# Causal attention with small heads: full-height score-row products, one head per bank, and value products for two steps at a time

### Which function is being tuned?

```python
B, S, E = x.shape                      # 4, 1024, 128; HEADS = 16, HEAD_DIM = 8
q = shape_heads(x @ Wq.T)
k = shape_heads(x @ Wk.T)
v = shape_heads(x @ Wv.T)
q = q * cos + rotate_half(q) * sin
k = k * cos + rotate_half(k) * sin
scores = jnp.einsum('bhqd,bhkd->bhqk', q, k) * HEAD_DIM ** (-0.5)
causal = jnp.triu(jnp.ones((S, S), dtype=bool), k=1)
scores = jnp.where(causal, -jnp.inf, scores)
attn = jax.nn.softmax(scores, axis=-1)
out = jnp.einsum('bhqk,bhkd->bhqd', attn, v)
out = out.transpose(0, 2, 1, 3).reshape(B, S, E)
return out @ Wo.T
```

### What was edited?

The 64-row layout of the operands goes: all four heads of a group now lie on the same rows, 72 rows of products, padding, and the three rows of the maximum at 96 to 98. A group's operands take 6 DMAs in place of 16, and its maximum rows 3 in place of 6. The score rows are computed one head and one bank (512 columns) at a time, over 96 rows, into three banks in turn; VectorE takes 576 maxima of 128x512 in place of 288 of 128x1024. The transposed scores come in pairs of heads into two tiles of two banks, and ScalarE takes one exponential per pair. TensorE's order in a step becomes: a pair of scores, two banks of score rows, a pair of scores, one bank of score rows; the values follow every second step, for two steps. The probabilities have four buffers in place of three, the row maxima run 19 steps ahead, and the transposed maxima land in the second score tile in place of a score-row tile.

```diff
     body(B // 2 - 1, True)
 
 
-
-
-
-LOADS = [(0, 0, 0, 3), (24, 1, 0, 3), (48, 2, 0, 2), (64, 2, 2, 3)], [(64, 0, 0, 3), (88, 1, 0, 3), (112, 2, 0, 2), (56, 2, 2, 3)]
-PADS = slice(72, P), slice(0, 56)
-MAX_ROW = 96, 0
-
-
 def load_operands(sp, io, keep, b, g):
 
     rows = slice(32 * g, 32 * g + 32)
-    for half, loads in enumerate(LOADS):
-        heads = slice(2 * half, 2 * half + 2)
-        for at, i, j0, j1 in loads:
-            for dst, src, parts in ((keep["Q4"], io["q_parts"], slice(i, i + 1)), (keep["K4"], io["k_parts"], slice(j0, j1))):
-                src = src[parts, bass.ds(b, 1), rows, :].rearrange("j b (d h) s -> d (j b) h s", h=GH)[:, :, heads, :]
-                src = src.rearrange("d j h s -> d j (h s)").broadcast_to([HD, j1 - j0, 2 * S])
-                sp.dma_start(dst[at:at + HD * (j1 - j0), g, heads, :].rearrange("p h s -> p (h s)"), src
-                             ).then_inc(keep["operands_loaded"][g], 16)
-
-
-OPS = 16 * 16
+    for i in range(3):
+        for dst, src, parts in ((keep["Q4"], io["q_parts"], [i, i, i]), (keep["K4"], io["k_parts"], [0, 1, 2])):
+            src = src[parts[0]:parts[0] + 1] if parts[0] == parts[2] else src
+            src = src[:, bass.ds(b, 1), rows, :].rearrange("j b (d h) s -> d (j b) (h s)", h=GH).broadcast_to([HD, 3, GH * S])
+            sp.dma_start(dst[24 * i:24 * i + 24, g, :, :].rearrange("p h s -> p (h s)"), src
+                         ).then_inc(keep["operands_loaded"][g], 16)
+
+
+OPS = 6 * 16
 
 
 def project_heads(nc, io, keep):
...
@@ -363,8 +351,8 @@
 
 STEPS = [(0, kb) for kb in range(4)] + [(1, kb) for kb in range(8)]
 NS = len(STEPS)
-ST_LEAD, MAX_LEAD = 2, 20
-TURN = 6
+ST_LEAD, MAX_LEAD = 2, 19
+TURN = 8
 
 
 
@@ -373,16 +361,8 @@
 DIAGONALS = [([(0, 0, 1), (3, 3, 1), (2, 2, 1), (1, 1, 1)], 12, 16), ([(4 + j, 4 + j, 1) for j in range(4)], 4, 16)]
 MAX_BANKS = (DIAGONALS + [([(4 + j, 0, 4)], 16 * j, 1) for j in range(4)]
              + [([(4 + j, 4, j), (4 - j, 0, 4 - j)], 16 * j + 8 - j, 1) for j in range(1, 4)])
-NPAIRS = 2 * len(MAX_BANKS)
-
-
-def max_pairs(step):
-
-
-    return [3 * (step // 2) + 2] if step % 2 else [3 * (step // 2), 3 * (step // 2) + 1]
-
-
-assert NPAIRS == sum(len(max_pairs(s)) for s in range(NS)) and MAX_LEAD % 2 == 0
+NBANKS = GH * len(MAX_BANKS)
+assert NBANKS == 3 * NS
 
 
 def span(step):
...
@@ -415,7 +395,7 @@
     NB = G * NS
     with ExitStack() as ctx:
         m = Scope(nc, ctx, "p2_")
-        PT = m.sb("probs", [P, 3, GH, 512])
+        PT = m.sb("probs", [P, 4, GH, 512])
         rowmax = m.sb("rowmax", [P, 2, GH, TB])
         slots = m.sb("block_max", [P, 2, GH, 4, 2, 8])
         negmax = m.sb("negmax", [GH * TB, P])
@@ -423,10 +403,10 @@
         max_parts = m.sb("max_parts", [GH * TB, 3, P], BF16)
         o_sb = m.sb("o_sb", [P, 2, 512])
         sums, inv_sums = (m.sb(n, [2 * H * 2, S // 2]) for n in ("sums", "inv_sums"))
-        st = [m.ps(f"st{i}", [P, 512]) for i in range(3)]
-        sq = [m.ps(f"sq{i}", [P, 2, 512]) for i in range(2)]
+        st = [m.ps(f"st{i}", [P, 2, 512]) for i in range(2)]
+        sq = [m.ps(f"sq{i}", [P, 512]) for i in range(3)]
         o_ps = m.ps("o_ps", [P, 512])
-        mt = sq[1][0:GH * TB, 0, 0:P]
+        mt = st[1][0:GH * TB, 1, 0:P]
 
         s_ops = keep["operands_loaded"]
         s_st, s_exp = m.sem("scores_ready"), m.sem("exps_done")
@@ -458,10 +438,8 @@
 
                 sp.wait_ge(s_sp, 5 * n + 10)
                 for i in range(3):
-                    for half, row in enumerate(MAX_ROW):
-                        heads = slice(2 * half, 2 * half + 2)
-                        sp.dma_start(Q4[row + i:row + i + 1, buf, heads, :].rearrange("a h (t q) -> a (h t) q", q=P),
-                                     max_parts[2 * TB * half:2 * TB * (half + 1), i, :]).then_inc(s_row, 16)
+                    sp.dma_start(Q4[96 + i:97 + i, buf, :, :].rearrange("a h (t q) -> a (h t) q", q=P),
+                                 max_parts[:, i, :]).then_inc(s_row, 16)
 
             def store_o(b, g, c):
...
@@ -496,52 +474,52 @@
 
         @block.tensor
         def _(pe):
-            def scores(b, i, h, last=False):
+            def scores(b, i, hp, last=False):
 
                 if last and i >= NB:
                     return
+                final = last and i // NS == G - 1
                 g, s = i // NS % G, i % NS
                 b = b + i // NB
                 c, kb = STEPS[s]
                 q0, w = span(s)
-                if s == 0 and h == 0:
-                    pe.wait_ge(s_row, 96 * (b * G + g + 1))
-                u = GH * ((b * G + g) * NS + s) + h
+                if s == 0 and hp == 0:
+                    pe.wait_ge(s_row, 48 * (b * G + g + 1))
+                u = 2 * ((b * G + g) * NS + s) + hp
                 pe.wait_ge(s_exp, u + 1)
-                pe.matmul(st[(GH * s + h) % 3][:, 0:w], K4[:, g, h, kb * P:(kb + 1) * P], Q4[:, g, h, q0:q0 + w],
-                          start=True, stop=True).then_inc(s_st, 1)
-
-            def maxima(b, i, last=False, turned=None):
+                if s == TURN and hp == 1 and not final:
+                    pe.wait_ge(s_neg, b * G + g + 3)
+                for h in (0, 1):
+                    mm = pe.matmul(st[hp][:, h, 0:w], K4[:, g, 2 * hp + h, kb * P:(kb + 1) * P],
+                                   Q4[:, g, 2 * hp + h, q0:q0 + w], start=True, stop=True)
+                mm.then_inc(s_st, 1)
+
+            def maxima(b, i, j, last=False):
 
                 if last and i >= NB:
                     return
-                g = i // NS % G
+                g, u = i // NS % G, 3 * (i % NS) + j
                 b = b + i // NB
-                for k, u in enumerate(max_pairs(i % NS)):
-                    if u == 0:
-                        pe.wait_ge(s_ops[g], OPS * (b + 1))
-                    h, bank = u // len(MAX_BANKS), sq[u % 2]
-                    runs, _, _ = MAX_BANKS[u % len(MAX_BANKS)]
-                    diagonal = u % len(MAX_BANKS) < len(DIAGONALS)
-                    if k == 0 and turned is not None:
-                        pe.wait_ge(s_neg, turned + 1)
-                    pe.wait_ge(s_max, NPAIRS * (b * G + g) + u + 1)
-                    if diagonal:
-                        for half in range(2):
-                            pe.matmul(bank[:, half, :].rearrange("p (k c) -> p k c", c=P), ident_bf[:, :],
-                                      tri[:, :].unsqueeze(1).broadcast_to([P, 4, P]), start=True, stop=False)
-                    at = 0
-                    for r, (qb, kb, w) in enumerate(runs):
-                        for half in range(2):
-                            rows = slice(64 * half, 64 * half + 64)
-                            mm = pe.matmul(bank[:, half, at * P:(at + w) * P], Q4[rows, g, 2 * half + h, qb * P:(qb + 1) * P],
-                                           K4[rows, g, 2 * half + h, kb * P:(kb + w) * P],
-                                           start=(r == 0 and not diagonal), stop=(r == len(runs) - 1))
-                        at += w
-                    mm.then_inc(s_sq, 1)
+                if u == 0:
+                    pe.wait_ge(s_ops[g], OPS * (b + 1))
+                h, bank = u // len(MAX_BANKS), sq[j]
+                runs, _, _ = MAX_BANKS[u % len(MAX_BANKS)]
+                diagonal = u % len(MAX_BANKS) < len(DIAGONALS)
+                pe.wait_ge(s_max, NBANKS * (b * G + g) + u + 1)
+                if diagonal:
+                    pe.matmul(bank[:, :].rearrange("p (k c) -> p k c", c=P), ident_bf[:, :],
+                              tri[:, :].unsqueeze(1).broadcast_to([P, 4, P]), start=True, stop=False)
+                at = 0
+                for r, (qb, kb, w) in enumerate(runs):
+                    mm = pe.matmul(bank[:, at * P:(at + w) * P], Q4[0:96, g, h, qb * P:(qb + 1) * P],
+                                   K4[0:96, g, h, kb * P:(kb + w) * P], start=(r == 0 and not diagonal),
+                                   stop=(r == len(runs) - 1))
+                    at += w
+                mm.then_inc(s_sq, 1)
 
             def transpose_max(n, par):
                 pe.wait_ge(s_cmb, 3 * (n + 1))
+                pe.wait_ge(s_neg, n + 1)
                 pe.matmul(mt, rowmax[:, par, :, :].rearrange("p h t -> p (h t)"), ident[:, :],
                           is_transpose=True, start=True, stop=True).then_inc(s_mt, 1)
 
@@ -557,42 +535,42 @@
                 if kb >= 4 * c:
                     pe.wait_ge(s_diag, TB * n + kb + 1)
                 else:
-                    pe.wait_ge(s_exp, GH * (n * NS + s) + GH + 3)
+                    pe.wait_ge(s_exp, 2 * (n * NS + s) + 4)
                 for j in range(GH):
                     mm = pe.matmul(o_ps[32 * j:32 * j + 32, q0 - c * 512:512], Vone[:, g % 2, kb, j, :],
-                                   PT[:, s % 3, j, 0:w], start=(kb == 0), stop=(kb == 4 * c + 3))
+                                   PT[:, s % 4, j, 0:w], start=(kb == 0), stop=(kb == 4 * c + 3))
```

(107 more changed lines are left out.)

### What does the profiler show before the change?

One profiled execution on the slowest core, in us unless ns is written; L12 is line 12 of the kernel. 1 busy time (PEld: TensorE's weight loads), 2 busy tenths in 40 slices (PEclk: granted clock), 3 DMA queues, 4 the chain that ended last, 5 costly groups with the idle time before them and its releaser, 6 DMA issues. The chain is left out here.

```text
span 1301.9 us, 22236 instructions
## 1 busy us (share of the span) xinstructions
PE 899.0 (69%) x5995; PEld 482.3 (37%) x6043; DVE 813.7 (63%) x1809; ACT 651.2 (50%) x1357; POOL 271.0 (21%) x348
## 2 busy tenths in 40 slices
PE   5536899899989999987133039932577999824990
PEld 3311222222222222222133039931335676622880
DVE  6649577667767777760586114438628999787127
ACT  2320677666756776777011015521357999721441
POOL 3450222222212222222143630035000000022001
PEclk9775899999999999999565569975787999956995
DMA  9332021211121211000812112221040000000002
GB/s 227 125 119 88 13 65 60 66 45 61 62 67 40 65 58 54 22 18 29 243 51 61 60 46 59 60 55 41 0 151 11 15 14 12 1 2 0 1 1 65
DMA packets 55227, 72.76 MB, mean 56 GB/s; under 512 B 9953, under 2 KB 38241, under 8 KB 54497
## 3 DMA queue, kind: packets, MB, share of 16 engines
q1 hardware_dynamic: 53088, 67.45, 16.8%
q0 software_dynamic: 2048, 4.20, 1.1%
HBM read 41.08 MB, written 24.38 MB: 50 GB/s over the span
## 5 line engine op out<-in xcount | busy, mean ns | idle before, releaser
L610 DVE TENSOR_REDUCE p_block_max<-p_sq 128x8 f32<-128x1024 f32 x288 | 340.2, 1220 | 139.6 <-PE p_sq L537 139.6
L644 ACT ACTIVATE p_probs<-p_st 128x512 f32<-128x512 f32 (+3 forms) x768 | 324.9, 502 | 133.9 <-PE p_st L511 101.8
L511 PE MATMUL p_st<-q_operands,k_operands 128*128 128x512 bf16 (+3 forms) x721 | 189.1, 332 | 36.0 <-DMA q_operands<-p_max_parts 15.0
L562 PE MATMUL p_o_ps<-p_probs,v_with_ones 128*32 128x512 f32 (+3 forms) x1536 | 166.7, 507 | 2.8 <-issue 2.8
L511 PEld LDWEIGHTS p_st<-q_operands,k_operands 128*128 128x128 bf16 x768 | 61.5, 97 | 223.9 <-ACT p_probs L644 168.3
L705 POOL TENSOR_SCALAR_AFFINE_SELECT p_probs<-p_probs 128x512 f32<-128x512 f32 x128 | 81.2, 634 | 177.7 <-ACT p_probs L644 173.9
L537 PE MATMUL p_sq<-k_operands,q_operands 64*128 64x128 bf16 (+3 forms) x1152 | 109.9, 290 | 11.3 <-DVE p_block_max L610 10.5
L1171 ACT ACTIVATE p_hT<-p_h_ps,ln_b 128x128 f32<-128x128 f32 x160 | 45.6, 368 | 108.3 <-PE p_h_ps L1131 108.3
L1464 PE MATMUL p_y_ps<-VP,p_pT 128*128 (+1 forms) x512 | 67.7, 287 | 10.4 <-ACT p_pT L1508 4.9
L1464 PEld LDWEIGHTS p_y_ps<-VP,p_pT 128*128 128x128 f32 x512 | 61.7, 197 | 33.7 <-ACT p_pT L1508 27.9
L1493 ACT ACTIVATE p_band_signs<-p_s_ps 128x1024 bf16<-128x1024 f32 x64 | 72.9, 1368 | 0.0
(11 more groups left out here) (204 smaller groups left out, 1468.3 us busy)
## 6 DMA issues: line engine op xcount, KB each, us to landing
heads_out<-p_o_sb SPq DMA_DIRECT2D x32, 256.0 KB, 2.1
q_operands<-q_parts SPq DMA_DIRECT2D x64, 96.0 KB
k_operands<-k_parts SPq DMA_DIRECT2D x64, 96.0 KB
w_all<-in_w SPq DMA_DIRECT2D x2, 2048.0 KB, 16.0
f_w<-in_f_w SPq DMA_DIRECT2D x2, 2048.0 KB, 10.0
q_parts<-p_split SPq DMA_DIRECT2D x4, 768.0 KB, 3.5
k_parts<-p_split SPq DMA_DIRECT2D x4, 768.0 KB, 3.5
sorted_in<-p_zeros SPq DMA_DIRECT2D x1, 2560.0 KB, 10.5
```

Source lines behind the costliest of these rows:

```text
L511: pe.matmul(st[(GH * s + h) % 3][:, 0:w], K4[:, g, h, kb * P:(kb + 1) * P], Q4[:, g, h, q0:q0 + w], start=True, stop=True).then_inc(s_st, 1)
L562: mm = pe.matmul(o_ps[32 * j:32 * j + 32, q0 - c * 512:512], Vone[:, g % 2, kb, j, :], PT[:, s % 3, j, 0:w], start=(kb == 0), stop=(kb == ...
L610: dve.tensor_reduce(heads[:, :, slot:slot + 3 * step + 1:step], sq[u % 2][:, :, :].rearrange("p h (k c) -> p h k c", c=P), AX.X, ALU.max). ...
L644: act.activation(PT[:, s % 3, h, 0:w], st[(GH * s + h) % 3][:, 0:w], ACT.Exp, scale=SCALE).then_inc(s_exp, 1)
```

### How fast was the old version?

| | before |
|---|---|
| time, median of 3 | 1304.42 us (1304.19 to 1306.11) |
| the profiled execution | 1303.62 us, its span 1301.9 us |
| first attention's steps (first to last `scores` product) | 128.6 to 614.8 us |
| VectorE: one maximum over 128x1024 | 1220 ns, 288 of them |
| ScalarE: one exponential, all shapes | 502 ns on average, 768 of them (of 128x384 on average) |
| granted TensorE clock, mean of the span | 0.85 |

### Faster or slower?

About level: a run takes 0.17% more time than it did.

The change makes next to no difference: 1307.53 us after (1304.09 to 1309.81, 20 runs), 1305.16 us before (1303.46 to 1307.03, 20 runs). The ratio is 1.0017, with a 95% interval of 1.0009 to 1.0025, so the kernel became slower by about 2 us, little but clear of the noise. I had forecast 1282 us, 22 us faster.

What follows compares the result with a forecast made beforehand. The prediction took TensorE to bound the stage, much of its busy time being changes of tile shape. Its terms, -70 +48 -12 -3 +15 = -22 us, gave 1282 us, range 1256 to 1316.

Steps and rivals of the forecast that it cites:

- TensorE bounds the stage: Attention stage: TensorE busy about nine tenths of it, VectorE and ScalarE waiting for its products; 192 steps of about 2.55 us.
- Fewer changes of shape: TensorE's steps: one entry to the values and one exit per two steps, 0.37 us less a step, 70 us over 190 steps.
- Score rows lose their side-by-side heads: Score rows: 14 plain pairs a group go from about 0.22 to 0.43 us as single banks, 48 us more; diagonal banks unchanged.
- The wait for stored maximum rows ends: Once a group TensorE waits up to 1.5 us for stored maximum rows; half as many stores end most of it, -12 us.
- The transpose's wait becomes one for the negation: Once a group TensorE's 1.2 us wait for the last maximum before the transpose becomes a wait for the negation, about even.
- Fewer operand loads save 3 us at the start: Start of the stage: fewer operand loads were to save about 3 us.
- New waits: Two score tiles: TensorE waits for paired exponentials in steps without values, +15 us; VectorE at 2.1 us stays under TensorE's 2.4.
- the strongest way to the other side: VectorE and ScalarE, held up during two value steps, cannot catch up; step grows to 2.6 us, 1314 us; slower had chance 0.23.

### Why was the prediction wrong?

The main cause of the measured outcome: doing the products with the values for two steps at a time costs more than it saves. With the values put back to every step and all else as changed, the kernel took 1287.5 us, 20 us less than the changed kernel (0.9862 of the kernel before, 0.9836 to 0.9888). The pairs alone, put into the kernel before, made it 17 us slower (1.0133, 1.0111 to 1.0155). The rest of the change is worth 17 us, and the pairs take it back. In the forecast it was the other way round: about 24 of the 70 us of saved changes of shape were to come from the pairs, and the rest of the change was to gain next to nothing.

Times below are of TensorE in the first attention, from the first score to the last product with the values, taken from start to start of its matmuls and less their columns. Point by point:

- *TensorE bounds the stage and loses 0.11 us on the way into the values and 0.15 us on the way out.* Right in size: 0.10 us in and 0.15 us out in the changed kernel. My working called it eight passes over the columns in four tiles; the trace has eight products, each of which goes over its columns twice (512 columns take 0.43 us to the next), so the 0.85 us that I used is right and the count was not. "TensorEngine Tiling (Array Packing)" of the Trainium skill, section Key Properties, says that a change of tiling mode drains TensorE; the trace agrees, with those two numbers, and with nothing lost where score rows and scores now have one shape.
- *Fewer changes of shape, -70 us.* A little less, 63 us. The full-height layout alone lowered what TensorE spent around the score rows beyond its columns from 14.9 + 17.6 + 5.5 + 2.7 = 40.7 us to 3.3 us. The pairs saved 26 us of ways into and out of the values (95 in place of 190).
- *Score rows lose their side-by-side heads, +48 us.* Too small: +56 us of columns in the stage (78.9 to 135.0). I had held that the diagonal banks cost the same; there too the matmuls of two heads had run side by side, which I misread in a group of eight matmuls of mixed widths.
- *The wait for stored maximum rows ends, -12 us.* Right: 15 us of idle time before, and 0.6 us with the full-height layout alone, which has three stores in place of six. *The transpose's wait becomes one for the negation, about even.* Nearly: from 20 us before to 15 us in the changed kernel, 12.6 of them for the negation.
- *Fewer operand loads save 3 us at the start.* Wrong: the first score comes at 128.2 us after and at 128.7 before. Ahead of it lie the first row maxima, in which TensorE is busy 36.3 of 38 us in the changed kernel, at half the clock, and VectorE 34.9.
- *A term that I left out.* Before, scores waited some 22 us for one of the three single score tiles, straight after another score. With two-bank tiles and the values each step this was 6 us.
- *New waits, +15 us, for exponentials alone, and VectorE stays under TensorE's pace.* This is the step that failed. It compared average loads per step: VectorE 2.1 us, ScalarE 1.8, TensorE 2.4. VectorE was even faster than that, 1.89 us for three maxima. But in a pair of value steps TensorE hands over nothing for 1.9 us. In one cycle of two steps ScalarE then stood idle 1.59 us and VectorE 1.75 us, and both had the work of two steps to do in the 3.1 us that followed, with only two score tiles and three score-row banks between them and TensorE. Between the kernel with values each step and the changed one, the time that VectorE held score rows rose from 0 to 16 us, and the time that exponentials held scores from 6.5 to 32.3 us. That is 42 us of new waits, where the forecast had 15, for the 26 that the pairs saved. I had named this as the strongest way to the other side, at 1314 us, and given it too little weight.

That it is both engines, each in part, two further runs showed. With half of the exponentials' work left out the changed kernel took 1280.9 us; the scores held by exponentials fell from 32.3 to 10.0 us, while VectorE's part did not fall (18 us). With half of the maxima's work left out it took 1281.8 us, and VectorE's waits went while those for exponentials stayed; 12 of its 26 us came from the start of the attention, where the granted clock had changed as well. What either would give with values each step wasn't run. So these two runs show which engines hold TensorE; that the pairs are the reason is shown by the waits that come and go with the pairs.

The items above nearly cancel: -63 of changes of shape, +56 of columns, -12, -5 and -16 of the waits that went, +42 of new ones make +2 us, and the stage measured -0.3. The forecast had -19 there.

By kernels: the full-height layout alone is +5 us (1309.5 us), the pairs +20 us, so the other parts, two-bank score tiles with one exponential for two heads, single-bank maxima, the new place of the transpose, are worth about -22 us together (1309.5 to 1287.5 us). They weren't run one by one. What the trace shows of them is that the waits for a score tile between two scores went from 21.1 us with the layout alone to 5.9 us, and that the first score comes 4 us sooner.

That a matmul's column is not worth a column of time in the changed kernel has its number too. Without the 128 mask products on the diagonals TensorE had 24 us less to do in the stage, and its waits there rose by 11 us; the kernel took 1293.8 us, 14 us less.

### What carries over to other kernels?

Grouping work on the busiest engine to save its fixed costs takes away what it feeds to others: price it by how long the others can live on what is buffered, not by their average load. Here 1.9 us without new scores, against two score tiles of 0.8 to 1.0 us of work, is where 26 us saved became 42 us of waits. A cure for one fixed cost (side-by-side heads given up so that shapes agree) has to be weighed with the columns that it puts in series: 55 us of columns against 37 us of changes of shape here. Only the shorter waits for the stored rows and the transpose, 16 us, brought it near even.

### What I had not expected of the hardware

While only row maxima are made, ahead of the first score, TensorE's granted clock is near the lower of its two levels, 1.2 GHz. Windows from 90 to 128 us, before and then changed (length; busy us and count of PE, PEld, DVE, ACT, POOL; granted clock, DMA share, GB/s):

```profile
90.00:128.00 38.00, 24.27 (x143) 6.48 (x143) 33.32 (x33) 0.27 (x1) 2.07 (x6) 0.54 0.31 95
```

```profile
90.00:128.00 38.00, 36.30 (x132) 12.70 (x134) 34.86 (x60) 0.27 (x1) 2.07 (x6) 0.50 0.30 94
```

With the columns in series TensorE is busy 36.3 of the 38 us, at a clock of 0.50, and VectorE 34.9: the stretch is nearly full on both. Halving the work of the maxima brought the first score forward by 12 us, but that doesn't tell which engine set the time, for the clock rose with it. From 100 to 110 us, changed kernel first, then half the maxima:

```profile
100.00:110.00 10.00, 10.00 (x37) 3.28 (x37) 9.84 (x17) 0.00 (x0) 0.00 (x0) 0.50 0.51 166
```

```profile
100.00:110.00 10.00, 9.56 (x63) 3.88 (x60) 9.75 (x31) 0.27 (x1) 1.53 (x5) 1.00 0.51 163
```

With half the maxima the clock rose between 94 and 96 us (0.50, 0.70 and 1.00 in three stretches of 2 us), while TensorE was busy 5.93 of the 6 us. Why it rose there and not in the changed kernel is not shown. Without the mask products TensorE had less to do, at a clock of 0.50 still, and the first score came 3 us sooner, so TensorE had a part in the time too.

A smaller point: matmuls of the two heads on separate 64-row halves ran fully side by side even at 128 columns. In the kernel before:

```profile
161.61 0.40 PE L537 MATMUL p_sq<-k_operands,q_operands 64*128 64x128 bf16 x8
161.94 0.60 PE L531 MATMUL p_sq<-tri,ident_bf 128*128 128x512 bf16 x2
```

Eight of them had passed 0.33 us later, when the next masks started; 0.21 us are the columns of four, and the rest, 0.1 us, goes with the change of shape.
